# Casting 11 of 24 gate and up tiles from memory to memory before the feed-forward starts, with 16 chunk buffers for x

**Profile.** The page is one execution under the profiler, slowest core; times in us unless marked ns, Lnnn a source line. Parts: engine busy times, 40 slices in busy tenths (PEclk is TensorE's granted clock), DMA queues, the critical chain, the costliest instruction groups (busy, mean ns, idle before and its releaser), DMA issues.

```text
span 2231.7 us, 60303 instructions; the slowest of 8 cores (2207.1 to 2231.7 us)
## 1 busy us (share of the span) xinstructions
PE 2096.9 (94%) x21120; PEld 1103.3 (49%) x21120; DVE 1662.0 (74%) x3402; ACT 1267.1 (57%) x3171; POOL 205.7 (9%) x281
## 2 busy tenths in 40 slices
PE   3899998999999999999877999999999999999998
PEld 2444544545555555545433445555555555555543
DVE  4456887768988998887344348998899899889823
ACT  2336765566767776664112257777777677777510
POOL 1000011010001001000240000000000100000015
PEclk9999999999999999999988999999999999999999
DMA  8886699966466546666896564645454464454678
GB/s 200 217 197 151 149 219 218 238 166 198 131 155 178 157 130 170 183 154 181 258 298 231 208 173 126 216 122 163 142 160 132 129 206 122 143 163 148 155 219 278
DMA packets 161925, 400.80 MB, mean 180 GB/s; under 512 B 52384, under 2 KB 69024, under 8 KB 159904
## 3 DMA queue, kind: packets, MB, share of 16 engines
q1 hardware_dynamic: 139776, 317.24, 47.9%
q0 software_dynamic: 13696, 52.44, 12.7%
q10 hardware_dynamic: 8160, 27.27, 3.8%
HBM read 329.76 MB, written 109.05 MB: 197 GB/s over the span
## 4 chain that ended last, share of the span: by engine, by line
PE 81%; DMA 13%; DVE 2%; issue 2%; ACT 1%; SPq 1%; ACTq 0%; DVEq 0%; POOLq 0%
PE ps_xy L1806 27%; PE ps_xy L1824 14%; PE ps_s L1682 7%; PE ps_s L1566 6%; PE ps_pm L1753 5%; PE ps_xy L1587 4%; PE ps_pm L1713 4%; DMA pool<-wguT 3%; PE ps_xy L1566 3%; DMA scr_gu<-pool 2%; PE ps_s L1533 2%; DMA pool<-x 1%; PE ps_pm L1682 1%; PE ps_pm L1723 1%; PE ps_xy L1533 1%
## 5 line engine op out<-in xcount | busy, mean ns | idle before, releaser
L1806 PE MATMUL ps_xy<-pool 128*128 128x512 bf16 x3072 | 794.5, 383 | 26.7 <-DMA pool<-wguT 19.4
L1025 ACT ACTIVATE pool<-ps_s,nm 128x1024 bf16<-128x1024 f32 (+5 forms) x512 | 485.3, 949 | 182.0 <-DVE nm L1294 177.8
L1294 DVE TENSOR_REDUCE nm<-ps_s 128x1 f32<-128x1024 f32 (+5 forms) x512 | 514.3, 1011 | 94.2 <-PE ps_s L1682 92.0
L1806 PEld LDWEIGHTS ps_xy<-pool 128*128 128x128 bf16 x3072 | 283.3, 98 | 330.3 <-issue 62.2
L1824 PE MATMUL ps_xy<-pool 128*128 128x512 bf16 x1536 | 382.0, 381 | 9.1 <-DMA pool<-wdT 5.4
L1398 DVE TENSOR_TENSOR pool<-pool 128x1024 bf16<-128x1024 bf16 (+7 forms) x768 | 370.3, 526 | 12.8 <-PE ps_pm L1753 10.7
L1682 PE MATMUL ps_s<-pool 128*128 128x512 bf16 (+2 forms) x960 | 253.1, 351 | 3.9 <-ACT pool L1025 3.2
L1824 PEld LDWEIGHTS ps_xy<-pool 128*128 128x128 bf16 x1536 | 141.4, 98 | 159.9 <-issue 19.3
L1753 PEld LDWEIGHTS ps_pm<-pool 128*128 128x128 bf16 x4352 | 164.1, 98 | 59.4 <-issue 1.4
L1010 ACT ACTIVATE pool<-ps_s,nm 128x128 bf16<-128x128 f32 x512 | 180.2, 379 | 14.7 <-PE ps_pm L1713 14.4
L1566 PE MATMUL ps_s<-pool 128*128 128x512 bf16 x688 | 160.9, 391 | 20.4 <-DVE pool L1216 13.5
(11 more groups left out here) (121 smaller groups left out, 2456.2 us busy)
## 6 DMA issues: line engine op xcount, KB each, us to landing
pool<-scr_gu SPq DMA_DIRECT2D x168, 512.0 KB, 4.1
pool<-scr_wd SPq DMA_DIRECT2D x56, 768.0 KB, 6.8
pool<-qtD SPq DMA_DIRECT2D x64, 256.0 KB, 7.4
pool<-x SPq DMA_DIRECT2D x64, 256.0 KB, 8.4
out<-pool ACTq DMA_DIRECT2D x62, 256.0 KB, 6.5
pool<-wguT POOLq DMA_DIRECT2D x24, 512.0 KB, 12.3
scr_gu<-pool SPq DMA_DIRECT2D x24, 512.0 KB, 11.6
pool<-x ACTq DMA_DIRECT2D x20, 512.0 KB, 9.4
```

The lines of the kernel that those rows point to most:

```text
L1025: a.activation(out=self.E[:, e0:e0 + w], in_=self.ring[sl][:, 0:w], func=AF.Exp, bias=self.nm[hp][:, j:j + 1], accum_out=self.acc[hp][:, j ...
L1294: ch.did(v.tensor_reduce(out=self.nm[n % 2][:, j:j + 1], in_=self.ring[sl][:, 0:w], axis=AXX, op=ALU.max, negate=True), s["mx"], NPC * n + ...
L1806: mm = t.matmul(self.ps_x if part == 0 else self.ps_y, self.wgu[U % NWG][:, 1024 * part + 128 * dc:1024 * part + 128 * dc + 128], self.xb[ ...
```

**Old kernel.**

| what | value |
|---|---|
| median of 3 runs (lowest to highest) | 2228.61 us (2222.85 to 2228.69) |
| profiled execution, its own time | 2233.24 us |
| span of its slowest core (fastest core) | 2231.7 us (2207.1) |
| busy share: TensorE, VectorE, ScalarE, GpSimd | 94%, 74%, 57%, 9% |
| projections' first matmul to first tile of v, about | 42 to 185 us |
| first block's gate and up, about | 263 to 426 us |
| casting loads of gate and up in 263 to 426 us | 20, 512 KB each, median 13.0 us from issue to landing |
| stores of gate and up tiles in 263 to 426 us | 23, 512 KB each, median 12.2 us |
| DMA issues of the same loads as bf16, whole span | 168, 512 KB each, median 4.1 us |

**Reference program.**

```python
xn = _layernorm(x)
q, k, v = xn @ Wq.T, xn @ Wk.T, xn @ Wv.T           # then per head:
scores = where(causal, q @ k.T / 8, -inf)
out_t = softmax(scores in own and previous segment) @ v
att = softmax(scores)
w = decayed sums of att over segments, normalized    # per segment and position
kv = einsum('bhrs,bshd,bshe->brhde', w, k, v);  out_lin = q @ kv
s = (tw * out_t + (1 - tw) * out_lin) @ Wc.T
gate, up = xn @ (w_gate/127).T, xn @ (w_up/127).T    # weights int32, 3072 x 1024
g = silu((silu(gate) * up) @ (w_down/127).T)         # w_down int32, 1024 x 3072
out = x + s * g
```

**Patch.** Eleven odd tiles of gate and up (3, 5, ..., 23) are cast by a DMA from the int32 weights straight to the scratch tensor, without passing the ring: five during the projections (as the evictions of q reach passes 6, 8, 10, 12 and 14) and six during v's matmuls (every 40 ticks from tick 24). In the first block these tiles are then loaded as bf16 on SyncE's queue and not stored. The other 13 tiles (0, 1, and the even ones) stay as they were. For the first entry x has 16 buffers: SyncE issues the first eight chunks at once, and ScalarE issues chunk lc + 8 behind its normalization of chunk lc, with no wait for a buffer. The casting loads of the q and k weights wait for other points: the first two for chunks 6 and 7 (before: 3 and 5), pass p from 2 on for 2p normalized chunks (before: 4 + p).

```diff
+AHEAD = (3, 5, 7, 9, 11, 13, 15, 17, 19, 21, 23)
+AHEAD_AT_ROUND = {6: 0, 8: 1, 10: 2, 12: 3, 14: 4}
+AHEAD_AT_TICK = {40 * k + 24: 5 + k for k in range(6)}
+def direct(U):
+    return U < NHC and U not in AHEAD
...
+        self.at = 40 * 1024
+        self.xin0 = [carve(D, F32) for _ in range(10)] + self.xin
...
-        g.wait_ge(s["x3"], 16)
         for p in range(8):
-            if p == 1:
-                g.wait_ge(s["x5"], 16)
-            if p >= 2:
-                g.wait_ge(s["lnx"], 4 + p)
+            if p == 0:
+                g.wait_ge(s["x6"], 16)
+            elif p == 1:
+                g.wait_ge(s["x7"], 16)
+            else:
+                g.wait_ge(s["lnx"], 2 * p)
             g.dma_start(out=self.wqk_sb[p], in_=self.wqkT[p]).then_inc(s["wp%d" % p], 16)
...
+        for w, k in AHEAD_AT_ROUND.items():
+            g.wait_ge(s["qe"], w)
+            self.pool_ahead(g, k)
...
+    def pool_ahead(self, g, k):
+        u = AHEAD[k]
+        g.dma_start(out=self.scr_gu[u], in_=self.wguT[u]).then_inc(self.sem["pc%d" % max(0, k - 4)], 16)
...
     def pool_gu(self, g, u):
+        if not direct(u):
+            return
...
+                if b == 0 and NT * i + tick in AHEAD_AT_TICK:
+                    g.wait_ge(s["vu"], (NT * i + tick) // 8)
+                    self.pool_ahead(g, AHEAD_AT_TICK[NT * i + tick])
...
-        for lc in range(6):
+        for lc in range(8):
             self.sp_x(sy, 0, lc)
...
-                    if u + NWG - 1 < 4 * NHC and not (b == 0 and u + NWG - 1 < NHC):
+                    if u + NWG - 1 < 4 * NHC and not (b == 0 and direct(u + NWG - 1)):
                         self.sp_gu(sy, b, u + NWG - 1)
...
+        if U in AHEAD:
+            k = AHEAD.index(U)
+            sy.wait_ge(s["pc%d" % max(0, k - 4)], 16 if k > 4 else 80)
         sy.dma_start(out=self.wgu[U % NWG], in_=self.scr_gu[u % NHC]).then_inc(s["lw%d" % (U % NWG)], 16)
...
+        if b == 0 and lc < 8:
+            a.dma_start(out=self.x_buf(b, lc + 8),
+                        in_=self.x[b, (lc + 8) * 128:(lc + 8) * 128 + 128, :]).then_inc(self.x_sem(b, lc + 8), 16)
```

More of the change, by code:

```diff
@@ L134, with loads_of, stores_of @@
              (143, 0, "ex", 20))
+AHEAD = (3, 5, 7, 9, 11, 13, 15, 17, 19, 21, 23)
[3 more added lines that the diff above has]
+    return U < NHC and U not in AHEAD
+def loads_of(U):
+    kind = direct(U)
+    n = len([x for x in range(U % NWG, U + 1, NWG) if direct(x) == kind])
+    return ("lc%d" if kind else "lw%d") % (U % NWG), 16 * n
+def stores_of(U):
+    return 16 * len([x for x in range(U % NWG, U + 1, NWG) if direct(x)])
 def by_tick(steps):
@@ L200, in __init__ @@
         self._alloc_psum()
-        names = ["const", "su_a", "su_v", "su_p", "vself", "aself", "pself",
+        names = ["const", "su_a", "su_v", "su_p", "vself", "aself",
                  "wv", "wvr", "wst", "wc", "cl", "cs0", "cs1", "cs2", "cs3", "cd0", "cd1", "cd2", "cd3",
@@ L209, in __init__ @@
                  "fy0", "fy1", "fy2", "fy3", "sh", "xh", "s", "sx", "xo"]
-        names += ["wp%d" % i for i in range(8)] + ["wr%d" % i for i in range(8)] + ["lc%d" % i for i in range(4)] + ["pd%d" % i for i in range(4)] + ["x%d" % i for i in range(6)] + ["fx%d" % i for i in range(8)] + ["fg%d" % i for i in range(4)] + ["fo%d" % i for i in range(8)]
+        names += ["wp%d" % i for i in range(8)] + ["wr%d" % i for i in range(4)] + ["lc%d" % i for i in range(4)] + ["pd%d" % i for i in range(4)] + ["x%d" % i for i in range(8)] + ["pc%d" % i for i in range(7)] + ["fx%d" % i for i in range(8)] + ["fg%d" % i for i in range(4)] + ["fo%d" % i for i in range(8)]
         self.sem = {n: nc.alloc_semaphore("s_" + n) for n in names}
@@ L443, in pool_gu @@
             g.wait_ge(s["gu"], 2 * (u - NWG + 1))
-            g.wait_ge(s["cs%d" % (u % NWG)], 16 * (u // NWG))
+            if direct(u - NWG):
+                g.wait_ge(s["cs%d" % (u % NWG)], stores_of(u - NWG))
         g.dma_start(out=self.wgu[u % NWG], in_=self.wguT[u]).then_inc(s["lc%d" % (u % NWG)], 16)
@@ L460, in pool_main @@
         s = self.sem
[L461 to L464, removed]
         for i in range(NR):
@@ L467, in pool_main @@
                 f = NT * i + tick - OFF
+                if b == 0 and NT * i + tick in AHEAD_AT_TICK:
+                    g.wait_ge(s["vu"], (NT * i + tick) // 8)
+                    self.pool_ahead(g, AHEAD_AT_TICK[NT * i + tick])
+                if b == 0 and f == 136 - OFF:
+                    self.pool_gu(g, 0)
+                    self.pool_gu(g, 1)
+                if b == 0 and f == 0:
+                    self.pool_gu(g, 2)
+                    g.wait_ge(s["xns"], 64)
                 kind, u, k = self.ffn_at(f)
@@ L588, in sp_wqk, with x_buf, x_sem @@
     def sp_wqk(self, sy, p):
-        sy.dma_start(out=self.wqk_sb[p], in_=self.scr_qk[p]).then_inc(self.sem["wr%d" % p], 16)
+        sy.dma_start(out=self.wqk_sb[p], in_=self.scr_qk[p]).then_inc(self.sem["wr%d" % (p // 2)], 16)
     def sp_x(self, sy, b, lc):
         s = self.sem
-        sy.dma_start(out=self.xin[lc % 6],
-                     in_=self.x[b, lc * 128:lc * 128 + 128, :]).then_inc(s["x%d" % (lc % 6)], 16)
+        sy.dma_start(out=self.x_buf(b, lc),
+                     in_=self.x[b, lc * 128:lc * 128 + 128, :]).then_inc(self.x_sem(b, lc), 16)
+    def x_buf(self, b, lc):
+        return self.xin0[lc] if b == 0 else self.xin[lc % 6]
+    def x_sem(self, b, lc):
+        return self.sem["x%d" % (lc % (8 if b == 0 else 6))]
     def x_count(self, b, lc):
-        return b * len(range(lc % 6, NCH, 6)) + lc // 6 + 1
+        return lc // 8 + 1 if b == 0 else lc // 6 + 3
     def out_rows(self, u):
@@ L761, in sp_cast @@
         if kind == "gu" and k == 15 and u < NHC:
-            sy.wait_ge(s["lc%d" % (u % NWG)], 16 * (u // NWG + 1))
-            sy.dma_start(out=self.scr_gu[u], in_=self.wgu[u % NWG]).then_inc(s["cs%d" % (u % NWG)], 16)
+            if direct(u):
+                sy.wait_ge(*self.sem_at(loads_of(u)))
+                sy.dma_start(out=self.scr_gu[u], in_=self.wgu[u % NWG]).then_inc(s["cs%d" % (u % NWG)], 16)
             if u >= 16 and u % 2 == 0:
@@ L821, in sp_gu, with sem_at @@
             sy.wait_ge(s["gu"], 2 * (U - NWG + 1))
-        if NHC <= U < NHC + NWG:
-            sy.wait_ge(s["cs%d" % (U % NWG)], 16 * (NHC // NWG))
+        if direct(U - NWG) or NHC <= U < NHC + NWG:
+            sy.wait_ge(s["cs%d" % (U % NWG)], stores_of(U - NWG))
+        if U in AHEAD:
+            k = AHEAD.index(U)
+            sy.wait_ge(s["pc%d" % max(0, k - 4)], 16 if k > 4 else 80)
         sy.dma_start(out=self.wgu[U % NWG], in_=self.scr_gu[u % NHC]).then_inc(s["lw%d" % (U % NWG)], 16)
+    def sem_at(self, at):
+        return self.sem[at[0]], at[1]
     def sp_block(self, sy, b, blk, after=None):
@@ L893, in act_xt @@
                 a.wait_ge(s["go%d" % j], 16 * 16 * b)
-        a.activation(out=self.xt[lc % 2], in_=self.xin[lc % 6], func=AF.Identity,
+        a.activation(out=self.xt[lc % 2], in_=self.x_buf(b, lc), func=AF.Identity,
                      scale=self.rstd[q % 2][:, lc % 4:lc % 4 + 1],
                      bias=self.nmr[q % 2][:, lc % 4:lc % 4 + 1]).then_inc(s["lnx"], 1)
-        if 1 <= lc < 11:
+        if b == 0 and lc < 8:
+            a.dma_start(out=self.x_buf(b, lc + 8),
+                        in_=self.x[b, (lc + 8) * 128:(lc + 8) * 128 + 128, :]).then_inc(self.x_sem(b, lc + 8), 16)
+        if b > 0 and 1 <= lc < 11:
             a.wait_ge(s["lnx"], it)
-            a.dma_start(out=self.xin[(lc + 5) % 6],
-                        in_=self.x[b, (lc + 5) * 128:(lc + 5) * 128 + 128, :]).then_inc(s["x%d" % ((lc + 5) % 6)], 16)
+            a.dma_start(out=self.x_buf(b, lc + 5),
+                        in_=self.x[b, (lc + 5) * 128:(lc + 5) * 128 + 128, :]).then_inc(self.x_sem(b, lc + 5), 16)
     def act_setup(self, a):
@@ L1180, in dve_stats @@
         mv = self.mv[q % 2]
-        v.wait_ge(s["x%d" % (lc % 6)], 16 * self.x_count(b, lc))
+        v.wait_ge(self.x_sem(b, lc), 16 * self.x_count(b, lc))
         bn = self.bn[:, 12 * k:12 * k + 12]
         ch.ready()
-        ch.did(v.bn_stats(out=bn[:, 0:6], in_=self.xin[lc % 6][:, 0:512]))
-        ch.did(v.bn_stats(out=bn[:, 6:12], in_=self.xin[lc % 6][:, 512:1024]))
+        ch.did(v.bn_stats(out=bn[:, 0:6], in_=self.x_buf(b, lc)[:, 0:512]))
+        ch.did(v.bn_stats(out=bn[:, 6:12], in_=self.x_buf(b, lc)[:, 512:1024]))
         ch.ready()
@@ L1561, in pe_proj @@
                     t.wait_ge(s["lncp"], NCH * b + 8 * half + 8)
-                t.wait_ge(s["%s%d" % (("wp", "wr")[b], p)], 16)
+                t.wait_ge(*((s["wp%d" % p], 16) if b == 0 else (s["wr%d" % (p // 2)], 32)))
             for dc in range(8):
@@ L1792, in pe_ffn @@
             if k == 0:
[L1793 to L1796, removed]
+                t.wait_ge(*self.sem_at(loads_of(U)))
                 if uu == 0:
```

**Effect.** The edit hardly moved the run time (-0.23%).

The changed kernel took 2224.07 us (median of 23 runs) against 2229.65 us of the kernel before, a ratio of 0.9977 with a 95% interval of 0.9966 to 0.9988: faster, but by 0.23%, about 5 us, where 24 were forecast. The forecast had given 0.08 to a change of less than 0.3%. Executions in which a die was disturbed are left out of this ratio and of all that follow, while the medians include them.

A forecast was written before the change was run, and what follows sets the result against it. It took TensorE to bound nearly the whole kernel, but the DMA engines the first block's gate and up. Gate and up 22, start 5, less 3 for projections made 24 us won: 2204 us predicted, range 2189 to 2219.

The forecast's parts named there:

- Gate and up: right in size: First block's gate and up: 28 us missing from TensorE's full work between 300 and 450 us, of which 22 counted won.
- 13 tiles keep their chain of store and load: First block's gate and up: tiles still going store, casting load, use through the ring; hence 22 us won, not 28.
- The failed step: Projections: five casts at DMA share 0.90 make stores of q and k late now and then, 3 us lost.
- its ways to a slower time: Slower side: casts cost the projections 13 us, start loses 5, ring's chain leaves 8 us gain: 2239 us; slower chance 0.05.
- the forecast's own 18 us: Projections: DMA time of the five casts landing there, at a DMA share of 0.90.
- the estimated 3.7: From gate and up's casting queue, 97 us for 24 tiles: by size a tile costs about 3.7 us of all 16 engines.
- room at a DMA share of 0.62: v's time: six casts, 22 us of DMA time, have room there; no loss counted.
- The start: 5 us forecast: Start: TensorE waits 33.4 us for normalized chunks; eight chunks ahead of the first weights give 5 us back, no more.

**Why the prediction was wrong.**

**The main cause.** The five tiles that GpSimd's queue casts during the projections of q and k gave back about all that the eleven casts won in gate and up. With those five left out and the same loads in gate and up, the kernel took 2199.7 us, a ratio of 0.9872 (0.9852 to 0.9892) to the kernel before; the change as made has 0.9977. The projections and v together took 213.8 us without the five and 236.2 us with them: 22.4 us lost, against 20.4 us won in gate and up.

**Gate and up: right in size.** For the first block's gate and up the forecast took busy time times clock in windows of 50 us as what could be won, 28 us, and counted 22, since 13 tiles keep their chain of store and load. The stage went from 163.1 to 142.8 us. With only the 16 buffers of x, and no cast ahead, it stayed at 162.3 us, so the casts did it. That it is the chain of those 13 tiles that keeps the rest was not tested.

**The failed step: 3 us for the casts in the projections.** The forecast said that five casts with 18 us of DMA time land where the DMA share is 0.90, that the stores of q and k "will come late now and then", and counted 3 us, without a working. They cost 22.4 us. The forecast put a larger loss among its ways to a slower time and not into the sum: 13 us, the 18 less 5 us of free DMA time. But those 5 us are of the one window from 100 to 150 us; over the whole stage before, 20 us of 136.8 were free (share 0.853), which would have held all five casts. Free DMA time was the wrong measure either way.

The whole DMA time that the casts added comes near the loss, with nothing taken off for free time. DMA time is here the DMA share of the projections' stretch, averaged over the cores, times its length: 0.925 of 130.8 us with no cast there, 0.990 of 147.3 with five, 0.929 of 140.3 with the first two, 0.985 of 137.7 with the last three. With x as before it is 0.853 of 136.8 us without casts and 0.929 of 149.3 with them.

| casts in the projections, us | free DMA time without them | DMA time added | projections longer | projections and v longer |
|---|---|---|---|---|
| all five, with 16 buffers of x | 9.8 | 24.8 | 16.5 | 22.4 |
| the first two | 9.8 | 9.3 | 9.5 | 10.9 |
| the last three | 9.8 | 14.6 | 6.9 | 12.7 |
| all five, and six in v's time, with x as before | 20.2 | 22.0 | 12.5 | 20.1 |

The first two would have fitted into the free 9.8 us, and cost 10.9; in the last row all but 2 us would have fitted, and the loss was 20.1. With the forecast's own 18 us booked in full its sum would have been 22 + 5 - 18 = 9 us, against 5 measured. The DMA time added is more than 18 us: by the share of the casting queue, 23.4% of 130.8 us without the five casts and 35.3% of 147.3 us with them, a cast took 4.3 us instead of the estimated 3.7; the rest is the other queues' packets, which took longer too.

The way from a late store to TensorE runs over the staging buffers: two sets for q and k, each filled again when its stores have landed. On one core the stores of k took 5.5 us in the median before the change, 7.9 us with all of it but the five casts, and 12.1 us with them; the longest took 26.8 us, and TensorE waited 19.4 us for VectorE, which waited for the stores. The mean of this wait over the cores is 12.6 us in the changed kernel and 2.2 us without the five casts; attention's first wait in v's time is 5.6 and 1.5 us. Of the 22.4 us, 16.7 are idle time of TensorE and 5.7 are more busy time for the same matmuls: with the casts the mean granted clock was 0.946 in the projections and 0.954 in v, without them 0.989 and 0.995. Why free DMA time did not help is argued from one core and not shown: there the DMA share fell to 0.66 while TensorE already stood waiting, after stretches at 1.10 and 1.19. No run gave q and k more staging buffers.

The Trainium skill, in "DMA: Bandwidth & Descriptors", section "Issuing engines are not separate DMA queues", says that transfers started by different engines run on the same 16 DMA engines and interleave. The trace agrees: with the five casts on GpSimd's queue, the stores of k on SyncE's took 12.1 us instead of 7.9.

**v: right on its room, wrong on its time.** The forecast gave the six casts in v's time room at a DMA share of 0.62 and no cost. They cost 1 to 2 us, no more than profiles differ by: v took 81.0 us with only the buffers of x changed and 83.0 us with the six casts and none of the five. But v took 88.8 us in the changed kernel, and 87.5 us with the six taken out and the five left in: the five casts act into v, by late stores of the last projections, and the forecast had nothing for that.

**The start: 5 us forecast, 11 there to be had.** The forecast expected 5 us back from eight chunks of x ahead of the first weights, and no more. The first projection came 5.2 us earlier, as forecast. With the buffers of x alone v began 11.1 us earlier, since the projections too shrank, by 5.1 us. In the changed kernel this is not seen, because the same stretch then lost 16.5 us to the casts.

The sums at the end of the first block: 496.0 us before; 484.4 with the buffers of x; 466.2 with the casts that lie in v's time and the loads of all eleven tiles; 488.2 with the five casts as well. After it little changed: from there to the mean span's end it is 1722 us before and 1720 us after.

**What to carry to other kernels.**

Work that is moved off a full DMA stage has to be paid where it lands. Where that stage waits for its own stores, book the whole DMA time that is added as lost time, not as a few late transfers, and take nothing off for a DMA share below 1 until a run shows that it helps: here free time of 10 and 20 us in the stage saved nothing that can be seen, while a share of 0.62 in v's time did take six casts for 1 to 2 us. Stores out of double-buffered staging can hold up TensorE as loads do; they held it up for 12.6 us here. A long wait that stands out in the chain need not be where the time goes: two casts beside the longest wait cost 5.5 us apiece and three away from it 4.2.

**What the runs showed of the hardware.**

Casting 512 KB of bf16 from 1 MB of int32, memory to memory, took 4.3 us of all 16 DMA engines, by the casting queue's share with and without five casts (3.5 to 5.6 us in the kernels with two, with three, and with five and x as before). SyncE's transfers in the same stage took 3 us more with the five (from 84 to 87 us). A full DMA share is no fixed rate: on one core the share was 0.99 at 171 GB/s with casts in the stretch, and 0.98 at 240 GB/s ahead of it without them.
